# Two graph layers on eight cores: new orders, PSUM banks and engines, f32 scores, paired layer-2 weights

## The chip, the cores and the metric

One Trainium2 chip, all 8 NeuronCores. Each core takes 4 of the 32 samples and works alone: no core waits for another. TensorE (PE) multiplies into PSUM (8 banks of 512 f32 columns over 128 partitions); VectorE (DVE) and ScalarE (ACT) read PSUM; GpSimd (POOL) works only on SBUF here; SyncE (SP) issues the transfers. The metric is device time in microseconds of the slowest core, from launch to end; the profile's span is a little shorter, from the first to the last instruction of a core.

## The reference

Input x is (32, 256, 256): 32 samples of 256 tokens with 256 features; adj is one 256x256 graph for all. Two residual layers:

```python
h = maximum(layernorm(x), 0)
q, k, v = (split_heads(h @ W.T + b) for each of q, k, v)   # 8 heads of 32
scores = q @ k.T / sqrt(32), -inf where adj == 0
x = x + softmax(scores) @ v, heads joined, @ Wo.T + bo
h = maximum(layernorm(x), 0)
mi, mj = h @ Wi.T, h @ Wj.T                                # W = [Wi, Wj]
x = x + deg * (mi + b) + adj @ mj                          # deg = adj.sum(axis=1)
```

All is float32. Q and K have large spread, so scores need nearly full f32 precision.

## The kernel before

All is in `graph_layers`, with one instruction list written by hand for each engine (block.sync, gpsimd, scalar, vector, tensor). A sample n has two token tiles t and two feature chunks c of 128. Semaphores count what is finished; an instruction list is a sequence of calls such as `scores(1, 0, (7, 3, 0, 1), freed=...)`, and `freed` names the semaphores that say that a bank's last reader is done. An engine takes its list strictly in order, so a call that waits holds everything behind it.

Precision is kept by splitting an operand into a high part (f32r, rounded) and a low part (the rest). A product is then three passes (`PASSES`: HI·HI, HI·LO, LO·HI) of f32r products.

For sample n the work is, in order:

- DVE takes statistics of X (`gather_1`, `moments_1`), POOL the inverse deviation (`scale_1`, with pow), DVE or POOL the normalised XN (`norm_1`).
- PE transposes XN (`turn_input`); ACT writes relu's high part HT (`input_hi`), DVE the low part (`input_lo`).
- PE projects Q, K (by feature) and V (by token) (`project_q`, `project_k`, `project_v`, 12 products each, L761 and L769). ACT writes Q's and K's high part with the bias (`q_hi`, `k_hi`, L302), DVE the low part (`q_lo`, `k_lo`, L507), DVE copies V (L530).
- `scores(n, c)` (L808) makes the scores of 4 heads: 24 products of 32 rows, four row strips of the array side by side, into four banks.
- For a head, DVE adds the mask, scales and takes the row minimum of the negated scores (`row_minima`, L542); ACT exponentiates with the row sum (`exps`, L320).
- For a pair of heads, PE transposes the probabilities into two banks (`turn_probs`, L832), ACT copies 1024 columns to PT (`copy_probs`, L329). PT has one buffer for all samples: ACT waits for `weigh` of the sample before.
- `weigh(n, c)` (L843) multiplies PT with V in plain f32, four column strips side by side. Denominators are inverted (`denominators`), spread over the heads' columns (`spread_reciprocals`, L557), transposed on PE (`turn_denominators`) and copied by ACT (`copy_denominators`); DVE multiplies (`normalise`), ACT and POOL (DVE for the last sample) split (`attended_hi`, `attended_lo`), PE projects (`project_out`, L769), DVE adds the input (`add_input`, L578).
- Layer 2: DVE and POOL take statistics (`gather_2`, `moments_2`, `scale_2`), DVE norms (`norm_2`), PE transposes (`turn_hidden`), ACT and DVE split (`hidden_hi`, `hidden_lo`). `neighbours` (Wj) and `own` (Wi) are 12 products of 256 columns each on PE; ACT and DVE split the former (`neighbours_hi`, `neighbours_lo`), DVE adds the latter times the degree (`add_own`); `aggregate` multiplies with the adjacency (L888), DVE adds (`add_aggregate`), SP stores.

The last sample goes through the end by halves (t = 0, 1). Weights are loaded with 1 KB runs, and each is split by ACT (`weight_hi`, L285) and POOL or DVE (`weight_lo`). `keep_busy` (L751) issues products of zeros on PE at the start (10 and 4) and at four places later (2, 1, 1, 1). The places in the lists that the prediction speaks of:

```python
            weight_hi('v')              # scalar, L356, ahead of
            k_hi(0, 0, bank=0)          # L357
            gather_1(1)                 # vector, L624, ahead of
            input_lo(0, 0, bank=0)      # L625
```

Of the kernel before, what the change touches and what calls it, by code (L numbers as in the profile page):

```python
# [20 lines left out]
PASSES = ((HI, HI), (HI, LO), (LO, HI))  # L21


def graph_layers(nc, x, weights, biases, bias_rows, adjacency, ident, out):
# [11 lines left out]
    x_t = x.rearrange("b (t p) f -> b p t f", p=P)  # L42
    out_t = out.rearrange("b (t p) f -> b p t f", p=P)

    with ExitStack() as ctx:
# [62 lines left out]
        w_hi, w_lo = ({w: sem(f"{part}_{w}") for w in "qkvoij"} for part in ("w_hi", "w_lo"))
        zeros_set, adj_turned, mask_ok, deg_ok, deg_bias_ok = (
            sem(n) for n in ("zeros_set", "adj_turned", "mask_ok", "deg_ok", "deg_bias_ok"))  # L110
        bn1_ok, mv1_ok, rs1_ok, xn1_ok, ht_mm, hthi_ok, ht_ok = (
            sem(n) for n in ("bn1_ok", "mv1_ok", "rs1_ok", "xn1_ok", "ht_mm", "hthi_ok", "ht_ok"))
        q_mm, qhi_ok, q_ok, k_mm, khi_ok, k_ok, v_mm, v_ok = (
            sem(n) for n in ("q_mm", "qhi_ok", "q_ok", "k_mm", "khi_ok", "k_ok", "v_mm", "v_ok"))
# [897 lines left out]
```

## Time and profile before

| | |
|---|---|
| time, median of 3 runs | 99.25 us (98.66 to 100.68) |
| profiled execution: time | 99.52 us |
| its span (slowest core, core 3) | 97.6 us (the cores: 94.6 to 97.6) |
| busy: PE, DVE, ACT, POOL | 83.0, 69.9, 68.5, 35.0 us |
| loads / stores | 3.61 MB / 1.05 MB a core |

Busy time of PE overstates its work, since its products overlap in the pipeline; the pitch from one call's start to the next is the better measure, and in the rows below starts are read for that. A row's last bracket or column says how long the engine idled before it and who released it. Lines are those of the kernel before.

### The profile page before, as it was taken

What the parts mean: (1) busy time and instruction counts of PE and PEld (TensorE: products, weight loads), DVE (VectorE), ACT (ScalarE), POOL (GpSimd) and SP (SyncE); (2) the same over time, 40 slices, a digit from 0 to 9 for tenths busy, and PEclk for the clock granted to TensorE, in tenths of its full rate; (3) what the DMA queues carried; (4) which work ended last, traced back from release to release, by engine and by line L of the source; (5) the groups of instructions that cost most, each with busy time, mean ns of one, the idle gap of its engine ahead of it and who ended that gap; (6) DMA issues with size and microseconds to landing.
All of it is one profiled execution on the core that took longest, in us unless ns stands there. A gap on an engine that the chain in (4) does not pass through costs nothing.

```text
span 97.6 us, 2711 instructions; the slowest of 8 cores (94.6 to 97.6 us)
## 1 busy us (share of the span) xinstructions
PE 83.0 (85%) x982; PEld 71.3 (73%) x982; DVE 69.9 (72%) x247; ACT 68.5 (70%) x191; POOL 35.0 (36%) x45
## 2 busy tenths in 40 slices
PE   5945390789996999997999899996999999999980
PEld 5924380579985987786989669895668974999880
DVE  0241808999959468969789993699498767869571
ACT  5015017547999999969999999999969997421310
POOL 1069315889989400005223000505305180065000
PEclk9999998557999999999999999999999999999999
DMA  2889898200000000000000000000300000030303
GB/s 57 152 213 214 173 310 288 71 7 3 0 3 0 0 7 0 0 7 0 0 0 7 3 0 7 0 0 0 114 0 3 7 0 0 0 107 7 107 7 107
DMA packets 4830, 4.84 MB, mean 50 GB/s; under 512 B 464, under 2 KB 4688, under 8 KB 4816
## 3 DMA queue, kind: packets, MB, share of 16 engines
q1 hardware_dynamic: 4816, 4.66, 17.6%
q8 instruction: 8, 0.13, 0.6%
q14 instruction: 6, 0.05, 0.2%
HBM read 3.61 MB, written 1.05 MB: 48 GB/s over the span
## 4 chain that ended last, share of the span: by engine, by line
PE 54%; DVE 18%; DMA 10%; issue 8%; SPq 4%; ACT 3%; DVEq 0%; ACTq 0%
PE banks L769 20%; PE banks L761 11%; DMA raw_v<-in_weights 10%; PE banks L843 6%; PE banks L817 6%; DVE PR L542 5%; PE banks L832 5%; PE banks L777 4%; SPq L168 4%; PE banks L888 2%; DVE XN L480 2%; DVE bn L469 1%; DVE HT L498 1%; ACT MJ L350 1%; DVE GT L498 1%
## 5 line engine op out<-in xcount | busy, mean ns | idle before, releaser
L320 ACT ACTIVATE PR<-PR,MN 128x256 f32<-128x256 f32 x64 | 31.8, 509 | 1.6 <-DVE MN L542 1.6
L542 DVE CUSTOM_DVE_ANT_0 PR<-banks,mask 128x256 f32<-128x256 f32 x64 | 23.2, 417 | 2.2 <-PE banks L817 2.1
L329 ACT ACTIVATE PT<-banks 128x1024 f32<-128x1024 f32 x16 | 16.0, 1020 | 0.1
L320 ACT ACTIVATION_READ_ACCUMULATOR PR<-PR,MN 128x1 f32 x64 | 12.9, 201 | 0.0
L244 POOL TENSOR_TENSOR OT<-OF,OT 128x512 fp32r<-128x512 f32 x3 | 3.9, 1286 | 22.0 <-ACT OT L339 22.0
L761 PE MATMUL banks<-HT,split_k 128*128 128x256 f32 x48 | 8.0, 320 | 3.3 <-DVE HT L498 3.3
L832 PE MATMUL banks<-idn,PR 64*128 64x64 f32 x256 | 10.8, 228 | 0.0
L250 POOL TENSOR_TENSOR X<-X,deg_bias 128x512 f32<-128x512 f32 x4 | 5.1, 1284 | 15.3 <-DVE X L578 15.3
L777 PE MATMUL banks<-idn,XN 128*128 128x128 f32 x32 | 5.9, 300 | 5.5 <-DVE K L507 3.2
L832 PEld LDWEIGHTS banks<-idn,PR 64*128 64x128 f32 x256 | 9.1, 139 | 2.0 <-issue 0.6
L469 DVE BATCH_NORM_STATS2 bn<-X 128x6 f32<-128x256 f32 x16 | 6.1, 414 | 5.5 <-DMA X<-in_x 5.5
L761 PEld LDWEIGHTS banks<-HT,split_k 128*128 128x128 f32 x48 | 7.1, 221 | 4.0 <-issue 2.4
L777 PEld LDWEIGHTS banks<-idn,XN 128*128 128x128 f32 x32 | 3.7, 150 | 7.0 <-issue 6.8
L817 PE MATMUL banks<-K,Q 32*128 32x256 f32 x192 | 8.5, 312 | 0.0
L755 PE MATMUL banks<-zeros 128*128 128x128 f32 x38 | 7.6, 359 | 1.0 <-DVE zeros L617 1.0
L843 PE MATMUL banks<-PT,V 128*32 128x256 f32 x128 | 8.1, 384 | 0.0
L480 DVE TENSOR_SCALAR XN<-X,mv,rs 128x256 f32<-128x256 f32 x12 | 5.5, 488 | 3.6 <-POOL rs L210 3.6
L817 PEld LDWEIGHTS banks<-K,Q 32*128 32x128 f32 x192 | 6.8, 201 | 1.5 <-issue 0.7
L755 PEld LDWEIGHTS banks<-zeros 128*128 128x128 f32 x38 | 6.7, 264 | 1.1 <-DVE zeros L617 1.0
L210 POOL TENSOR_TENSOR rs<-ve,minus_half 128x2 f32<-128x2 f32 (+1 forms) x10 | 6.8, 680 | 0.8
L769 PE MATMUL banks<-split_o,OT 128*128 128x256 f32 x48 | 6.5, 283 | 0.6 <-issue 0.6
L769 PE MATMUL banks<-split_j,GT 128*128 128x256 f32 x48 | 6.6, 286 | 0.3 <-DVE GT L498 0.2
(67 smaller groups left out, 155.0 us busy)
## 6 DMA issues: line engine op xcount, KB each, us to landing
X<-in_x SPq DMA_DIRECT2D x3, 256.0 KB, 6.3
rows<-in_bias_rows SPq DMA_DIRECT2D x1, 384.0 KB, 10.2
X<-in_x SPq DMA_DIRECT2D x2, 128.0 KB, 3.0
raw_k<-in_weights SPq DMA_DIRECT2D x1, 256.0 KB, 4.7
raw_q<-in_weights SPq DMA_DIRECT2D x1, 256.0 KB, 5.0
adj_i<-in_adjacency SPq DMA_DIRECT2D x1, 256.0 KB, 7.5
raw_v<-in_weights SPq DMA_DIRECT2D x1, 256.0 KB, 9.7
raw_o<-in_weights SPq DMA_DIRECT2D x1, 256.0 KB, 9.0
```

Source lines behind the costliest of these rows:

```text
L320: done = act.activation(PR[n][:, h, t], PR[n][:, h, t], ACT.Exp, scale=-1.0, bias=MN[n][:, h, t:t + 1], accum_out=DEN[n][:, h, t:t + 1])
L329: act.activation(PT[:, u], banks[:, bank:bank + 2], ACT.Copy).then_inc(pt_ok, 1)
L469: done = dve.bn_stats(bn[:, i], src[:, i])
L480: done = dve.tensor_scalar(dst[:, i], src[:, i], mv[:, i, 0:1], rs[:, i:i + 1], ALU.subtract, ALU.mult)
L542: done = dve.tensor_tensor_reduce(out=PR[n][:, h, t], in0=by_tile(bank, None)[:, t], in1=mask[:, t], scale=-SCALE, scalar=3e38, op0=ALU.ad ...
L755: pe.matmul(banks[:, bank, :P], zeros[:], zeros[:], start=True, stop=True)
L761: done = pe.matmul(dst[:, N * i:N * i + N], w[:, u, k, P * k_out:P * k_out + P], src[:, v, k], start=(m == 0), stop=(m == len(products) - 1))
L769: done = pe.matmul(by_tile(bank, t)[:, i], src[:, u, k, tokens(tile)], w[:, v, k], start=(m == 0), stop=(m == len(products) - 1))
L777: done = pe.transpose(in_chunks(bank, t)[:, c, P * i:P * i + P], src[:, tile, P * c:P * c + P], idn[:])
L817: done = pe.matmul(by_tile(banks_of_heads[a], None)[:, t], Q[n][rows_a, u, c, tokens(t)], K[n][rows_a, v, c], start=(m == 0), stop=(m == l ...
L832: done = pe.transpose(banks[:, bank + g, at_col:at_col + P // 2], PR[n][rows_g, h, t, tokens(k)], idn[rows_g, rows_g])
L843: done = pe.matmul(in_chunks(bank, None)[HD * a:HD * a + HD, c].rearrange("p (t g i) -> p t g i", t=TT, g=2), V[n][:, k, HD * h:HD * h + H ...
```

## The change

- Layouts: x, weights, adjacency and the output lie in tiles in memory, so that each partition reads 2 KB (4 KB for Wj and Wi together) in one run. X[0] is one transfer instead of two halves, the other loads get another order, and the output is written into X instead of the raw weights' buffers.
- Q and K are kept in one f32 buffer each; `scores` makes one f32 product a head and tile (8 a call) instead of three f32r ones (24). The low parts of Q and K are gone; ACT or DVE adds the bias in the one copy.
- Wj and Wi lie side by side: `second_layer` makes products of 512 columns, 6 a tile, into one bank a tile, in place of `neighbours` and `own`. Their two halves are split by one ACT and one POOL instruction.
- PT has two buffers.
- Copies move between engines: 7 of 16 `copy_probs` to DVE, as well as Q of sample 1, K of sample 3, `copy_denominators(1)`, `attended_hi(1)`, `hidden_hi(0)`. POOL takes `norm_2` of samples 0 and 2 and the spread of samples 1 and 2, and gives `norm_1(2)` and Q's low weights to DVE, taking V's.
- All orders and PSUM banks are new. The layer-2 products of all samples come after the last scores. Zeros are multiplied only at the start (16 products).
- Many semaphores are split by sample, which has no instruction of its own.

The diff, cut to its core:

```diff
-        Q = two("Q", [P, 2, FC, N], F32R)
-        K = two("K", [P, 2, FC, N], F32R)
+        Q = two("Q", [P, FC, N])
+        K = two("K", [P, FC, N])
...
-        PT = sb("PT", [P, PAIRS, 2, 2 * N])
+        PT = two("PT", [P, PAIRS, 2, 2 * N])
...
+load(X[0][:], x[0], x_loaded[0])
+load(idn[:], ident, ident_loaded)
+load_weight("k", K_W)
+load_weight("q", Q_W)
+load(bias_cols[:], biases, bias_loaded)
+load(adj_i[:], adjacency[0], adj_loaded)
+load(X[1][:], x[1], x_loaded[1])
+load_weight("v", V_W)
+load(rows[:], bias_rows.rearrange("(a s f) -> a s f", a=1, s=3).to_broadcast([P, 3, D]), rows_loaded)
+load_weight("o", O_W)
+load(X[2][:], x[2], x_loaded[2])
+load(raw_ji[:], weights[:, J_W:I_W + 1], weight_loaded["ji"])
+load(X[3][:], x[3], x_loaded[3])
+load(adjT_i[:], adjacency[1], adjT_loaded)
...
 # gpsimd, order
 scale_1(0, 0)
 scale_1(0, 1)
-weight_lo('k')
-weight_lo('q')
+weight_lo("k")
 scale_1(1)
+weight_lo("v")
 add_out_bias(0)
 add_out_bias(1)
-weight_lo('o')
-weight_lo('i')
 scale_1(2)
-norm_1(2)
-add_out_bias(2)
-weight_lo('j')
 scale_1(3)
 norm_1(3)
+weight_lo("o")
+add_out_bias(2)
 add_out_bias(3)
+second_layer_lo()
+spread_reciprocals(1)
 attended_lo(0)
 add_deg_bias(0)
+spread_reciprocals(2)
 scale_2(0)
+norm_2(0)
 attended_lo(1)
+attended_lo(2)
 add_deg_bias(1)
 scale_2(1)
-attended_lo(2)
+scale_2(2)
+norm_2(2)
 add_deg_bias(2)
-scale_2(2)
-add_deg_bias(3)
 scale_2(3, 0)
 scale_2(3, 1)
+add_deg_bias(3)
...
 # scalar, new order
+weight_hi("k")
+input_hi(0, 0, bank=5)
+input_hi(0, 1, bank=4)
+weight_hi("q")
+copy_k(0, 0, bank=7)
+copy_q(0, 0, bank=0)
+copy_k(0, 1, bank=1)
+weight_hi("v")
+copy_q(0, 1, bank=1)
 exps(0, 0)
 exps(0, 1)
+input_hi(1, bank=1)
 exps(0, 2)
 exps(0, 3)
 exps(0, 4)
 exps(0, 5)
 exps(0, 6)
+copy_k(1, bank=2)
 exps(0, 7)
+input_hi(2, bank=0)
+copy_probs(0, 1, (2, 3))
+copy_probs(0, 0, (4, 5))
+weight_hi("o")
+copy_q(2, bank=1)
+second_layer_hi()
 exps(1, 0)
 exps(1, 1)
 exps(1, 2)
+copy_k(2, bank=2)
+input_hi(3, bank=0)
+copy_probs(0, 3, (1, 2))
+copy_denominators(0, bank=5)
 exps(1, 3)
 exps(1, 4)
 exps(1, 5)
 exps(1, 6)
 exps(1, 7)
 exps(2, 0)
+attended_hi(0)
 exps(2, 1)
 exps(2, 2)
 exps(2, 3)
 exps(2, 4)
+copy_probs(1, 3, (4, 5))
+copy_q(3, bank=1)
 exps(2, 5)
 exps(2, 6)
 exps(2, 7)
+copy_probs(2, 1, (4, 5))
+copy_probs(2, 2, (2, 3))
+copy_denominators(2, bank=6)
 exps(3, 0)
 exps(3, 1)
 exps(3, 2)
 exps(3, 3)
 attended_hi(2)
+copy_probs(3, 0, (0, 1))
 exps(3, 4)
+copy_probs(3, 1, (2, 3))
 exps(3, 5)
 exps(3, 6)
 exps(3, 7)
+neighbours_hi(0, pair=(0, 1))
+copy_probs(3, 2, (5, 6))
 copy_denominators(3, bank=4)
 attended_hi(3, 0)
 attended_hi(3, 1)
+hidden_hi(1, bank=6)
+hidden_hi(2, bank=5)
+neighbours_hi(1, pair=(6, 7))
+hidden_hi(3, 0, bank=0)
+neighbours_hi(2, pair=(4, 5))
+hidden_hi(3, 1, bank=3)
+neighbours_hi(3, 0, pair=(1, 1))
+neighbours_hi(3, 1, pair=(7, 7))
...
 # vector, new order
 dve.memset(zeros[:], 0.0).then_inc(zeros_set, 1)
 gather_1(0, 0)
+moments_1(0, 0)
 gather_1(0, 1)
 moments_1(0, 1)
 norm_1(0, 0)
 norm_1(0, 1)
+input_lo(0, 0, bank=5)
+input_lo(0, 1, bank=4)
+weight_lo("q")
+degrees()
 gather_1(1)
+mask_edges()
 moments_1(1)
+row_minima(0, 0, bank=3)
 norm_1(1)
+row_minima(0, 1, bank=6)
+row_minima(0, 2, bank=5)
+row_minima(0, 3, bank=4)
+row_minima(0, 4, bank=2)
+row_minima(0, 5, bank=7)
+row_minima(0, 6, bank=0)
 gather_1(2)
+input_lo(1, bank=1)
 moments_1(2)
+copy_v(0, bank=6)
+row_minima(0, 7, bank=3)
+norm_1(2)
 gather_1(3)
+moments_1(3)
...
-        for m, (u, v) in enumerate(PASSES):
-            for a in range(HC):
-                rows_a = slice(HD * a, HD * a + HD)
-                done = pe.matmul(by_tile(banks_of_heads[a], None)[:, t], Q[n][rows_a, u, c, tokens(t)],
-                                 K[n][rows_a, v, c], start=(m == 0), stop=(m == len(PASSES) - 1))
+        for a in range(HC):
+            rows_a = slice(HD * a, HD * a + HD)
+            done = pe.matmul(by_tile(banks_of_heads[a], None)[:, t], Q[n][rows_a, c, tokens(t)],
+                             K[n][rows_a, c], start=True, stop=True)
     done.then_inc(s_mm, 1)
 
...
+def second_layer(n, t=None, pair=(0, 1), freed=()):
+    if n == 0:
+        pe.wait_ge(w_lo["ji"], 1)
+    pe.wait_ge(gt_ok[n], own_left(n, last(t)))
+    await_readers(freed)
+    for tile in tiles(t):
+        products = [(k, u, v) for k in range(FC) for u, v in PASSES]
+        for m, (k, u, v) in enumerate(products):
+            done = pe.matmul(banks[:, pair[tile]], GT[n][:, u, k, tokens(tile)],
+                             split_ji[:, v, k].rearrange("p w f -> p (w f)"),
+                             start=(m == 0), stop=(m == len(products) - 1))
+    done.then_inc(ji_mm, 1)
...
 # tensor, new order
+keep_busy(16, bank=0)
+turn_input(0, 0, bank=5)
+turn_input(0, 1, bank=4)
+project_k(0, 0, bank=7)
+project_q(0, 0, bank=0)
+project_k(0, 1, bank=1)
+scores(0, 0, (3, 6, 5, 4))
+project_q(0, 1, bank=1, freed=((k_ok[0], 2),))
+turn_input(1, bank=1, freed=((q_ok[0], 2),))
+scores(0, 1, (2, 7, 0, 3))
+project_v(0, bank=6, freed=((min_ok, 2),))
+turn_probs(0, 0, (4, 5), freed=((min_ok, 4),))
+project_k(1, bank=2)
+project_q(1, bank=7)
+turn_input(2, bank=0)
+turn_probs(0, 1, (2, 3), freed=((k_ok[1], 1),))
+turn_probs(0, 2, (6, 7), freed=((q_ok[1], 1),))
+project_q(2, bank=1)
+scores(1, 0, (4, 5, 6, 7), freed=((pt_ok[0][0], 1), (pt_ok[0][2], 1),))
+turn_input(3, bank=0)
+project_k(2, bank=2)
+scores(1, 1, (3, 1, 4, 5), freed=((min_ok, 10), (q_ok[2], 1),))
+weigh(0, 0, bank=6, freed=((min_ok, 11),))
+project_v(1, bank=7, freed=((min_ok, 12),))
+turn_probs(0, 3, (1, 2), freed=((k_ok[2], 1), (min_ok, 14),))
+turn_probs(1, 0, (3, 4), freed=((min_ok, 15),))
+turn_denominators(0, bank=5, freed=((min_ok, 16),))
+scores(2, 0, (0, 1, 2, 7), freed=((v_ok, 2), (pt_ok[0][3], 1),))
+weigh(0, 1, bank=6)
+project_k(3, bank=5, freed=((r_ok[0], 1),))
+project_q(3, bank=1, freed=((min_ok, 18),))
+scores(2, 1, (3, 4, 0, 2), freed=((min_ok, 19),))
+turn_probs(1, 1, (6, 7), freed=((of_ok, 1),))
+turn_denominators(1, bank=3, freed=((min_ok, 21),))
+turn_probs(1, 2, (4, 5), freed=((min_ok, 22),))
+project_out(0, bank=6, freed=((pt_ok[1][1], 1),))
+turn_probs(1, 3, (4, 5), freed=((pt_ok[1][2], 1),))
+project_v(2, bank=7)
+turn_probs(2, 0, (4, 5), freed=((pt_ok[1][3], 1),))
+scores(3, 0, (0, 2, 6, 1), freed=((x1_ok, 1),))
+project_v(3, bank=7, freed=((v_ok, 3),))
+turn_probs(2, 1, (4, 5), freed=((pt_ok[2][0], 1),))
+weigh(1, 0, bank=0, freed=((min_ok, 25),))
+turn_probs(2, 2, (2, 3), freed=((r_ok[1], 1),))
+turn_probs(2, 3, (4, 5), freed=((pt_ok[2][1], 1),))
+turn_denominators(2, bank=6, freed=((min_ok, 27),))
+weigh(1, 1, bank=0)
+scores(3, 1, (1, 2, 3, 6), freed=((r_ok[2], 1), (min_ok, 28),))
+weigh(2, 0, bank=5, freed=((pt_ok[2][3], 1),))
+weigh(2, 1, bank=5)
+turn_hidden(0, bank=4)
+turn_probs(3, 0, (0, 1), freed=((min_ok, 29),))
+project_out(1, bank=7)
+turn_probs(3, 1, (2, 3), freed=((min_ok, 31),))
+project_out(2, bank=5)
+second_layer(0, pair=(0, 1), freed=((pt_ok[3][0], 1),))
+turn_probs(3, 2, (5, 6), freed=((x1_ok, 3),))
+turn_probs(3, 3, (2, 3))
+weigh(3, 0, bank=7)
+turn_denominators(3, bank=4)
+weigh(3, 1, bank=7)
+turn_hidden(1, bank=6)
+aggregate(0, bank=3)
+turn_hidden(2, bank=5)
+project_out(3, 0, bank=2)
 project_out(3, 1, bank=4)
+second_layer(1, pair=(6, 7))
+second_layer(2, pair=(4, 5), freed=((x1_ok, 5),))
+turn_hidden(3, 0, bank=0, freed=((mib_ok, 1),))
+aggregate(1, bank=2)
+turn_hidden(3, 1, bank=3)
+second_layer(3, 0, pair=(1, 1))
+second_layer(3, 1, pair=(7, 7))
 aggregate(2, bank=6)
+aggregate(3, 0, bank=0)
+aggregate(3, 1, bank=3)
```

## Rows read from the trace of the kernel before

**Rows 1.** The page: busy time of each engine, and DMA packets by size.

```profile
PE 83.0 (85%) x982; PEld 71.3 (73%) x982; DVE 69.9 (72%) x247; ACT 68.5 (70%) x191; POOL 35.0 (36%) x45
...
DMA packets 4830, 4.84 MB, mean 50 GB/s; under 512 B 464, under 2 KB 4688, under 8 KB 4816
```

**Rows 2.** The table by stage: stretch, length, busy us (count) of each engine.

```profile
22.00:79.00 57.00, 54.09 (x749) 46.19 (x749) 46.21 (x187) 54.62 (x165) 19.65 (x20) 0.99 0.02 7
79.00:97.60 18.60, 15.54 (x152) 13.20 (x148) 12.33 (x30) 6.48 (x13) 4.13 (x8) 1.00 0.13 44
```

**Rows 3.** The timeline of the start: start us, us, engine, instruction, idle before.

```profile
4.81 0.43 DVE L469 BATCH_NORM_STATS2 bn<-X 128x6 f32<-128x256 f32 x1 [1.33 <-DMA X<-in_x]
...
11.43 0.95 PE L761 MATMUL banks<-HT,split_k 128*128 128x256 f32 x6 [2.24 <-DVE HT L498]
...
14.33 0.63 ACT L285 ACTIVATE split_v<-raw_v 128x512 fp32r<-128x512 f32 x1 [5.56 <-DMA raw_v<-in_weights]
...
17.78 1.09 PE L777 MATMUL banks<-idn,XN 128*128 128x128 f32 x4 [3.23 <-DVE K L507]
...
22.12 0.51 ACT L320 ACTIVATE PR<-PR,MN 128x256 f32<-128x256 f32 x1 [1.58 <-DVE MN L542]
```

**Rows 4.** The table by stage again, with clock, DMA share and GB/s last.

```profile
7.50:10.00 2.50, 1.30 (x10) 1.14 (x10) 0.41 (x2) 1.18 (x3) 2.44 (x2) 1.00 0.98 205
...
12.50:15.00 2.50, 2.04 (x18) 1.83 (x16) 0.01 (x1) 0.67 (x2) 0.17 (x1) 1.00 0.95 319
...
17.50:20.00 2.50, 2.22 (x24) 1.93 (x28) 2.50 (x9) 1.29 (x4) 2.37 (x2) 0.50 0.17 56
```

**Rows 5.** The timeline of the end: PE, ACT and DVE.

```profile
69.42 0.98 PE L817 MATMUL banks<-K,Q 32*128 32x256 f32 x24
...
77.58 0.50 ACT L320 ACTIVATE PR<-PR,MN 128x256 f32<-128x256 f32 x1
...
78.07 3.01 ACT L329 ACTIVATE PT<-banks 128x1024 f32<-128x1024 f32 x3
...
94.57 0.90 DVE L615 TENSOR_TENSOR raw_j<-banks,raw_j 128x256 f32<-128x256 f32 x2
```

**Rows 6.** The groups of instructions by form: busy us, mean ns of one.

```profile
L542 DVE CUSTOM_DVE_ANT_0 PR<-banks,mask 128x256 f32<-128x256 f32 x64 | 23.2, 417 | 2.2 <-PE banks L817 2.1
...
L507 DVE SCALAR_TENSOR_TENSOR K<-banks,bias_cols,K 128x256 fp32r<-128x256 f32 x8 | 3.6, 475 | 0.2 <-ACT K L302 0.2
...
L302 ACT ACTIVATE K<-banks,bias_cols 128x256 fp32r<-128x256 f32 x8 | 3.4, 461 | 0.4 <-PE banks L761 0.4
...
L227 POOL TENSOR_SCALAR XN<-X,mv,rs 128x256 f32<-128x256 f32 x4 | 5.0, 1257 | 0.5 <-POOL rs L210 0.5
```

**Rows 7.** The timeline of PE in the middle: one line a call, starts give pitches.

```profile
35.46 0.71 PE L832 MATMUL banks<-idn,PR 64*128 64x64 f32 x16
36.10 0.66 PE L777 MATMUL banks<-idn,RDX 128*128 128x128 f32 x4
...
38.18 1.93 PE L843 MATMUL banks<-PT,V 128*32 128x256 f32 x32
...
60.21 1.68 PE L769 MATMUL banks<-split_i,GT 128*128 128x256 f32 x12
61.82 0.98 PE L817 MATMUL banks<-K,Q 32*128 32x256 f32 x24
62.73 1.20 PE L888 MATMUL banks<-MJ,adjT_r 128*128 128x256 f32 x8
```

**Rows 8.** The timeline of DVE in the middle.

```profile
34.86 0.43 DVE L557 COPY RDX<-RD 128x512 f32<-128x512 f32 x1
...
57.79 0.68 DVE L530 TENSOR_TENSOR V<-banks,rows 128x512 f32<-128x512 f32 x1
58.39 0.68 DVE L563 TENSOR_TENSOR OF<-banks,RS 128x512 f32<-128x512 f32 x1
...
66.78 0.93 DVE L557 COPY RDX<-RD 128x512 f32<-128x512 f32 x1
```

More of the change, by code:

```diff
@@ L50, in sem, with each, two @@
             return ctx.enter_context(nc.semaphore(name))
-        raw = {w: sb(f"raw_{w}", [P, FC, D]) for w in "qkvoij"}
-        split = {w: sb(f"split_{w}", [P, 2, FC, D], F32R) for w in "qkvoij"}
+        def each(name, shape, dt=F32):
+            return [sb(f"{name}_{n}", shape, dt) for n in range(B)]
+        def two(name, shape, dt=F32):
+            buffers = [sb(f"{name}_{i}", shape, dt) for i in range(2)]
+            return [buffers[n % 2] for n in range(B)]
+        raw = {w: sb(f"raw_{w}", [P, FC, D]) for w in "qkvo"}
+        split = {w: sb(f"split_{w}", [P, 2, FC, D], F32R) for w in "qkvo"}
+        raw_ji = sb("raw_ji", [P, 2, FC, D])
+        split_ji = sb("split_ji", [P, 2, FC, 2, D], F32R)
         bias_cols = sb("bias_cols", [P, 2 * FC])
@@ L108, in graph_layers @@
[L108 to L114, printed above, removed]
@@ L126, in entered @@
+        pt_ok = [[sem(f"pt_ok_{i}_{u}") for u in range(PAIRS)] for i in range(B)]
         def entered(n, t=1):
@@ L199, in _ @@
+            load(adjT_i[:], adjacency[1], adjT_loaded)
+            for n in range(B - 1):
+                store(n)
+            store(B - 1, 0)
+            store(B - 1, 1)
             sp.wait_ge(stored, N_DMA * (B - 1 + TT))
@@ L361, in _, with neighbours_hi @@
-            k_hi(0, 1, bank=3)
-            input_hi(1, bank=0)
-            weight_hi('i')
-            weight_hi('j')
+                before(act, ji_mm, n)
+                act.activation(GT[n][:, HI, :, tokens(t)], in_chunks(bank, t), ACT.Relu).then_inc(gthi_ok[n], 1)
+            def neighbours_hi(n, t=None, pair=(0, 1)):
+                act.wait_ge(ji_mm, left(n, last(t)))
+                before(act, a_mm, n)
+                act.activation(MJ[n][:, HI, span(t)], one_a_tile(pair, t)[:, :, 0], ACT.Copy).then_inc(mjhi_ok[n], 1)
@@ L831, in turn_probs @@
                                 at_col = N * (h % 2) + P // 2 * (TT * k + t)
-                                done = pe.transpose(banks[:, bank + g, at_col:at_col + P // 2],
+                                done = pe.transpose(banks[:, pair[g], at_col:at_col + P // 2],
                                                     PR[n][rows_g, h, t, tokens(k)], idn[rows_g, rows_g])
@@ L856, in project_out @@
                     pe.wait_ge(w_lo["o"], 1)
-                pe.wait_ge(ot_ok, left(n, last(t)))
+                pe.wait_ge(ot_ok[n], own_left(n, last(t)))
                 await_readers(freed)
@@ L932, in _ @@
-            turn_denominators(1, bank=1, freed=((pt_ok, 8),))
-            weigh(1, 0, bank=2)
-            weigh(1, 1, bank=2)
-            turn_probs(2, 0, bank=5, freed=((min_ok, 22), (min_ok, 23),))
-            neighbours(0, bank=1, freed=((r_ok, 2),))
-            turn_probs(2, 1, bank=3, freed=((min_ok, 21),))
-            own(0, bank=2, freed=((of_ok, 2),))
-            scores(3, 0, (0, 5, 6, 7), freed=((pt_ok, 9), (v_ok, 4), (min_ok, 24),))
-            aggregate(0, bank=1)
-            project_out(1, bank=2, freed=((mib_ok, 1),))
@@ L951, in _ @@
-            turn_probs(3, 1, bank=4, freed=((of_ok, 3), (min_ok, 29),))
-            keep_busy(1, bank=6, freed=((min_ok, 30),))
-            own(1, bank=7)
-            project_out(2, bank=6)
-            neighbours(1, bank=7, freed=((mib_ok, 2),))
-            turn_probs(3, 2, bank=2, freed=((pt_ok, 13),))
-            turn_probs(3, 3, bank=0)
-            turn_denominators(3, bank=4, freed=((pt_ok, 14),))
-            weigh(3, 0, bank=5)
-            weigh(3, 1, bank=5)
-            aggregate(1, bank=7)
```

594 lines of the change are left out of this document (237 added, 357 removed).

## The prediction

> **What bounds it now.** I read the page's shares first: PE, DVE, ACT and POOL are busy 85, 72, 70 and 36% of the span, so by its average none is the limit [rows 1]. The table by stage splits this [rows 2]: up to 22 us the chip fills up; from 22 to 79 ACT is busy 54.6 of 57 us and PE 54.1, DVE 46.2; after 79 ACT falls to 6.5 of 18.6 while PE keeps 15.5. Three stages with three limits.
>
> The start in order of time [rows 3]: PE gets its first K projection at 11.43, after 2.24 us idle, because DVE takes sample 1's statistics ahead of HT's low part. ACT then stands 5.56 us at the split of V's weights until raw_v has landed at 14.33; behind it in ACT's queue stand the copies of K and Q, and behind those PE, 3.23 us idle before 17.78. The first exponential is at 22.12. The second table by time [rows 4] shows what else this costs: at 17.5 to 20 PE's granted clock is 0.50 (1.2 GHz). It also shows DMA 98% busy for 205 GB/s where 1 KB reads run, and 95% for 319 GB/s where the 3 KB reads of `rows` run; nearly all packets are under 2 KB [rows 1].
>
> The end in order of time [rows 5]: the last scores start at 69.42 and take 0.91; the last exponential and three PT copies are over at 81.1; DVE's last add ends at 95.47.
>
> **Loads after the change.** ACT has 68.5 us. Seven of 16 PT copies go to DVE, 1.0 us each [rows 5]: -7.0; four half copies of Q and K at 0.42 [rows 6]: -1.7; one denominator copy and two high parts at about 0.6: -1.8. That leaves 58.0.
>
> DVE has 69.9. The low parts of Q and K vanish: 16 at 0.45 (K's eight are 3.6 us [rows 6]), -7.1. Two second norms and two spreads go to POOL, about -3.0; one first norm comes back, +0.9. DVE reads 512 columns of PSUM at a pitch of 0.60 [rows 8] and 256 at 0.36 (23.2 us for 64, with mask [rows 6]), so a PT copy of 1024 costs 1.08 to 1.20; ACT does it in 1.0, the lower bound. I take 1.13: seven are +7.9. Q and K halves (four at 0.42) +1.7, three more copies at 0.6 +1.8. Sum 72.1: DVE becomes the fullest of the three.
>
> PE: a scores call is 24 f32r products in 0.91 us, 0.038 each [rows 7]; it becomes 8 f32 ones. The only f32 products of 256 columns today are those of `weigh`: 16 products show as 32 records in 1.9 us [rows 7], 0.06 a record, four column strips side by side. Sixteen records are then 0.95, nearly as now. Lower bound: eight at 0.038, 0.3. Upper bound: four row strips one after the other, 16 records at four times 0.06, 3.8. I take 0.95: `weigh` is the nearest row, and today's row strips overlap as its column strips do.
> The Trainium skill (FP8 and Floating Point Precision, TensorE Precision Notes) says that true FP32 takes four passes through the array. The row shows two records a product, not how many passes each holds. By the page a call would be 32 passes in place of 24, an estimate of 1.21 us by today's pitch, and the eight calls 2.1 us longer in sum than by the row.
>
> The second layer: `neighbours` and `own` are 24 products of 256 columns a sample, twelve in 1.61 us [rows 7]; side by side they are 12 of 512. Bounds 1.6 (the weight load sets the pitch) and 3.2 (the columns do); I take 2.6, nearer the upper since the columns are as many as before: -0.6 a sample. A sample today costs PE 1.8 (three transpose calls), 4.8 (projections), 1.8 (scores), 2.6 (turn_probs), 1.9 (weigh), 1.5 (project_out), 3.2 and 1.1 (aggregate), 18.7; four less 2.4 are 72.4. The five keep-busy products left out later on lay in PE's waits and cost nothing.
>
> PT in two buffers removes ACT's wait for the `weigh` of the sample before. ACT is 96% full there, so that wait is worth nothing by itself.
>
> **The walk.** I lay the new queues side by side: each instruction starts when its engine is free and its last releaser done (0.05 to 0.2 us hand-over). Pitches: exponentials of a head 0.98 [rows 5], row minimum 0.7 [rows 6], the rest as above, a norm on POOL 2.5 (two tiles of 1.26 [rows 6]).
>
> Start: X[0] lands whole at about 4.5 (its second half is there at 4.81 today [rows 3]) and HT's low part is done at 9.05, as nothing stands before it. K, Q, K of the first chunks follow to 11.6, and with the low parts gone the first scores at 11.65. DVE must first pass degrees, X[1]'s statistics and the mask; adj now comes ahead of X[1]; row minimum (0,0) begins at 12.8. ACT still stands at V's weights ahead of copy_q(0,1). I put raw_v at 12.5, between 10 (all at 319 GB/s in place of 205) and 14.3 (no faster). First exponential at 14.0, at the latest 16.3: 6 to 8 us earlier.
>
> From there ACT sets the time: head 1 waits until 15.8 (DVE norms sample 1 before its row minimum), the other heads, two input copies and K's copy run to 25.0, two PT copies to 27.0; they free banks for scores(1,0) at 27.4. PE idles 13.4 to 15.2 and 18.9 to 20.6 meanwhile.
>
> From 27.4 PE's own queue sets it. Up to the end of scores(3,1) it holds six scores calls (5.7), six projections (9.4), a transpose of input (0.6), four half weighs (3.8), three denominators (1.8), nine turn_probs (5.8) and one project_out (1.5): 28.6 us, and 1 us of waits for PT copies: 57.0, where it was 70.33. ACT and DVE have some 37 and 39 us of work between the first scores and here, 45 us, so they follow.
>
> Behind the last scores PE has more left than before, since the second layers of all four samples now stand there: weigh 3.8, five transposes 2.9, turn_probs 2.6, project_out 4.4, second layers 10.4, aggregates 4.4: 28.5 us against some 24. With 0.3 of waits the last aggregate ends at 85.7. DVE has 21 us after its last row minimum at 61.7, so it follows too; its last add ends at 86.15. From there before has 2.1 us to its span's end and 1.9 to its time (97.6 and 99.52): 90.2. Before, PE idles 2.9 of 57 us in the middle stage [rows 2]; my walk leaves 1.3 in 58, so I add 0.8, half of what lies between: **91.0**. The profiled 99.52 lies 0.3% above the median of 99.25.
>
> What covers the free edits: POOL's norms of samples 0 and 2 take 2.5 us in place of 0.8, ready at 57.2 and 70.2, and PE asks at 58.9 and 72.0; beyond that cover each us late is one on PE. Loading X[0] in one piece costs its first half 1 us, hidden behind raw_k, which ACT awaits anyway.
>
> **Rivals.**
> 1. An f32 product is worth four f32r ones: 32 at 0.038, 1.21 a call. PE sets the time, so eight times 0.26 count: 93.1. For it speaks that two records are the least that the trace shows, against it the 0.06 of `weigh`.
> 2. DVE becomes the bound with its old idle share. It was busy 46.2 of 57 us in the middle [rows 2]; from 12.8 it has 72.1 - 5 = 67 us left, at 81% 82.8 us: last add 95.6, time 99.6, no change. For it: its copies slow down when POOL works, the same RDX copy took 0.43 at 34.86 and 0.93 at 66.78, where POOL was adding [rows 8], and POOL gets more work. Against: its old idle time was mostly waiting for ACT, which has 10 us less.
> The Trainium skill (SBUF — State Buffer, Who interferes with whom) says that a DVE copy in its two-port mode and GpSimd lock each other out of shared ports. The two RDX rows agree with that.
> 3. The other side: row strips do not overlap in f32. A call takes 3.8 us, the eight 23 more: 114. The sign turns at 91.0 + 8 (p - 0.95) = 101.5, p = 2.3 us. Against it: today's f32r strips do overlap.
> 4. The start stays: raw_v at 14.3 and adj no earlier, first exponential at 16.3, 2.3 us later, or the clock falls again in the two early gaps (before, PE had idled 3.23 us; these are 1.8 and 1.7), about 1.5: 93.3, with both 94.8.
>
> **How the numbers follow.** Forecast 0.55, its own range 87.5 to 94 (second layers at 1.6 or 3.2 a sample are 4.0 less or 2.4 more, the start 1 either way). Rival 1 0.14, rival 4 0.14; all these are faster: 0.83. Rival 2 0.10, of which 0.01 beyond 2%; rival 3 0.07. So faster by over 2% (about what a measurement of this kernel can tell from no change) 0.83, within 0.09, slower 0.08. The range takes the first three cases with their bounds: down to 91.0 less 4.0 (second layer at its lower bound) is 87.0; up to rivals 1 and 4 together, 93.1 + 3.8 = 96.9, so 97.0.
>
> **What would show it.** First exponential near 14 and no wait of ACT for raw_v ahead of K's copy; scores calls of 0.95 or 1.2; last scores at 57; PE over 95% busy from 27 on; PT copies of 1.1 on DVE; a pitch of 0.22 for second-layer products. Wrong if scores calls exceed 2 us, or if PE shows gaps of several us behind PT copies or norms.

## The result and the profile after

The changed kernel takes 95.28 us (median of four runs, 95.11 to 96.13), the kernel before 98.95 beside it: a ratio of 0.967, 95% interval 0.957 to 0.978. It is faster, as forecast, and 95.28 lies in the range of 87 to 97, but it gained 3.7 us where 91.0 meant 8.3. The profiled run took 95.11 us with a span of 93.2 on its slowest core.

Each run lists the span of all eight cores, and the time is that of the slowest plus some 1.85 us. The median core went from 95.3 to 92.4 us. Below, "median core" is that median over the runs that a comparison uses; it is steadier than the time, which one core decides. Ratios, medians and the times of the experiments leave out slow executions (over 1.5% above the kernel's fastest, or with one die behind the other).

Page of the kernel after: busy time of each engine and DMA packets by size [rows 1].

```profile
PE 82.7 (89%) x864; PEld 67.4 (72%) x864; DVE 76.6 (82%) x241; ACT 60.5 (65%) x176; POOL 38.0 (41%) x48
...
DMA packets 2749, 4.82 MB, mean 52 GB/s; under 512 B 432, under 2 KB 816, under 8 KB 2736
```

The loads were forecast as ACT 58.0 and DVE 72.1. ACT came out at 60.5; DVE has 4.5 us more than its list, and the start shows where some of them are. The timeline of the start of the kernel after [rows 3], all engines (start us, us, engine, instruction, idle before):

```profile
6.91 1.26 POOL L240 TENSOR_TENSOR split_k<-raw_k,split_k 128x512 fp32r<-128x512 f32 x1
6.97 1.35 DVE L488 TENSOR_SCALAR XN<-X,mv,rs 128x256 f32<-128x256 f32 x1 [0.46 <-POOL rs L211]
...
12.18 1.15 PE L841 MATMUL banks<-K,Q 32*128 32x256 f32 x16
...
12.72 0.62 ACT L308 ACTIVATE split_v<-raw_v 128x512 fp32r<-128x512 f32 x1
...
13.43 1.28 POOL L240 TENSOR_TENSOR split_v<-raw_v,split_v 128x512 fp32r<-128x512 f32 x1
...
14.23 1.91 DVE L488 TENSOR_SCALAR XN<-X,mv,rs 128x256 f32<-128x256 f32 x2
...
14.66 1.32 POOL L254 TENSOR_TENSOR X<-X,rows 128x512 f32<-128x512 f32 x1
...
14.70 0.50 ACT L343 ACTIVATE PR<-PR,MN 128x256 f32<-128x256 f32 x1
...
16.28 0.63 PE L803 MATMUL banks<-idn,XN 128*128 128x128 f32 x4 [2.05 <-DVE XN L488]
...
16.86 0.51 ACT L343 ACTIVATE PR<-PR,MN 128x256 f32<-128x256 f32 x1 [1.08 <-DVE MN L548]
```

ACT's split of V's weights at 12.72 waits for no DMA (before: 5.56 us), and the first exponential is at 14.70, 7.4 us earlier. But twice a norm on DVE lies beside a long instruction of POOL and takes 1.35 us for one tile or 1.91 for two; the norm at 6.11, with no such instruction beside it, takes 0.41 for one tile, that at 23.44 takes 0.74 for two. Behind the second stand row minimum (0,1), ACT's second head (1.08 us idle at 16.86) and PE's transpose (2.05 us idle).

The table by stage of the kernel after [rows 2, 4] (stretch, length, busy us of PE, PEld, DVE, ACT, POOL, then clock, DMA share, GB/s):

```profile
22.00:60.00 38.00, 35.64 (x472) 29.07 (x476) 34.74 (x123) 32.72 (x100) 17.66 (x18) 1.00 0.01 2
...
17.50:20.00 2.50, 2.50 (x20) 1.85 (x13) 2.09 (x15) 2.50 (x10) 0.00 (x0) 0.50 0.03 7
```

PE is now the fullest in the middle (94%), not ACT; and after the gap ahead of 16.28 its granted clock is 0.50 (1.2 GHz) for a while, as before.

PE's timeline in the middle and at the end, and DVE's last adds [rows 5, 7]:

```profile
28.69 1.15 PE L841 MATMUL banks<-K,Q 32*128 32x256 f32 x16
29.77 0.66 PE L803 MATMUL banks<-idn,XN 128*128 128x128 f32 x4
...
32.40 1.15 PE L841 MATMUL banks<-K,Q 32*128 32x256 f32 x16 [0.55 <-DVE MN L548]
...
38.46 1.15 PE L841 MATMUL banks<-K,Q 32*128 32x256 f32 x16 [0.56 <-DVE V L538]
...
47.75 1.64 PE L795 MATMUL banks<-split_o,OT 128*128 128x256 f32 x12 [0.47 <-DVE PT L557]
...
60.45 1.93 PE L867 MATMUL banks<-PT,V 128*32 128x256 f32 x32
...
67.29 2.96 PE L899 MATMUL banks<-split_ji,GT 128*128 128x512 f32 x12
70.18 1.21 PE L855 MATMUL banks<-idn,PR 64*128 64x64 f32 x32
...
77.57 5.77 PE L899 MATMUL banks<-split_ji,GT 128*128 128x512 f32 x24
83.17 0.38 PE L803 MATMUL banks<-idn,XN 128*128 128x128 f32 x2
...
87.90 2.27 PE L912 MATMUL banks<-MJ,adjT_r 128*128 128x256 f32 x16
...
89.38 1.34 DVE L643 TENSOR_TENSOR X<-banks,X 128x512 f32<-128x512 f32 x3
```

From start to start a scores call takes 1.08 us, the first sample's second layer 2.89, the next two together 5.60. PE has three waits of about half a microsecond here, a fourth of 0.48 at 45.88. Beside the walk of the prediction:

| stretch | forecast | after | all edits (last but one run) |
|---|---|---|---|
| to scores(1,0) | 27.4 | 28.69 | 26.95 |
| on to the end of scores(3,1) | 29.6 | 31.76 | 31.14 |
| on to the end of the last aggregate | 28.7 | 29.72 | 29.44 |
| on to the end of the span | 2.6 | 3.03 | 3.17 |
| added for further waits | 0.8 | | |
| sum, the span | 89.1 | 93.2 | 90.7 |

Every stretch missed, by 1.3, 2.2, 1.0 and 0.4 us; the 0.8 that the prediction added behind its walk makes up for some of it, and 4.1 us remain. The table's core is the slowest. In the same run `scores(1, 0)` starts at 26.6 to 28.7 us on the eight cores, at 27.85 in the median; from there to the start of the last scores every core takes 30.5 to 30.7 us, and from there to its end 33.8 to 34.2. So the cores differ in their start alone. The experiments ask why.

### The profile page after: what moved, and what is told of

Its sections match the earlier page's. It is cut to its first block, busy times and chain, and to the rows that moved or that the text cites. A ratio compares the mean times of both kernels' runs of the same rounds, so it can differ in the third digit from the quotient of the medians.

```text
span 93.2 us, 2429 instructions; the slowest of 8 cores (91.2 to 93.2 us)
## 1 busy us (share of the span) xinstructions
PE 82.7 (89%) x864; PEld 67.4 (72%) x864; DVE 76.6 (82%) x241; ACT 60.5 (65%) x176; POOL 38.0 (41%) x48
## 4 chain that ended last, share of the span: by engine, by line
PE 60%; DVE 24%; issue 8%; ACT 3%; POOL 1%; DVEq 0%; ACTq 0%; POOLq 0%
PE banks L795 10%; PE banks L787 9%; PE banks L841 9%; PE banks L867 7%; PE banks L781 7%; PE banks L899 6%; PE banks L855 6%; DVE PR L548 5%; PE banks L803 4%; DVE XN L488 3%; DVE HT L509 3%; DVE MJ L626 2%; ACT HT L320 2%; DVE OT L591 1%; PE banks L912 1%
## 5 line engine op out<-in xcount | busy, mean ns | idle before, releaser
L899 PE MATMUL banks<-split_ji,GT 128*128 128x512 f32 x48 | 11.8, 397 | 0.0
L351 ACT ACTIVATE PT<-banks 128x1024 f32<-128x1024 f32 x9 | 9.1, 1024 | 2.9 <-PE banks L855 2.7
L209 POOL TENSOR_SCALAR ve<-mv 128x2 f32<-128x2 f32 (+1 forms) x10 | 2.3, 227 | 20.9 <-DVE mv L483 20.9
L841 PE MATMUL banks<-K,Q 32*128 32x256 f32 x128 | 9.6, 414 | 1.2 <-DVE V L538 0.6
L899 PEld LDWEIGHTS banks<-split_ji,GT 128*128 128x128 f32 x48 | 8.8, 188 | 2.0
L557 DVE COPY PT<-banks 128x1024 f32<-128x1024 f32 x7 | 8.5, 1221 | 1.3 <-PE banks L855 1.3
L795 PEld LDWEIGHTS banks<-split_v,HT 128*128 128x128 f32 x48 | 7.0, 222 | 1.5 <-issue 1.4
L488 DVE TENSOR_SCALAR XN<-X,mv,rs 128x256 f32<-128x256 f32 x10 | 6.7, 696 | 1.6 <-POOL rs L211 1.6
L224 POOL TENSOR_SCALAR XN<-X,mv,rs 128x256 f32<-128x256 f32 x6 | 7.6, 1268 | 0.7 <-POOL rs L211 0.7
L795 PE MATMUL banks<-split_v,HT 128*128 128x256 f32 x48 | 7.8, 320 | 0.0
```

The source lines that it names most:

```text
L351: act.activation(PT[n][:, u], banks[:, pair[0]:pair[1] + 1], ACT.Copy).then_inc(pt_ok[n][u], 1)
L488: done = dve.tensor_scalar(dst[:, i], src[:, i], mv[:, i, 0:1], rs[:, i:i + 1], ALU.subtract, ALU.mult)
L557: dve.tensor_copy(PT[n][:, u], banks[:, pair[0]:pair[1] + 1]).then_inc(pt_ok[n][u], 1)
L795: done = pe.matmul(by_tile(bank, t)[:, i], src[:, u, k, tokens(tile)], w[:, v, k], start=(m == 0), stop=(m == len(products) - 1))
L841: done = pe.matmul(by_tile(banks_of_heads[a], None)[:, t], Q[n][rows_a, c, tokens(t)], K[n][rows_a, c], start=True, stop=True)
L899: done = pe.matmul(banks[:, pair[tile]], GT[n][:, u, k, tokens(tile)], split_ji[:, v, k].rearrange("p w f -> p (w f)"), start=(m == 0), st ...
```

## The experiments

**Is PE's queue the limit, and what is "side by side" worth?** Two edits change PE's work alone (the diffs from here on are shortened).

```diff
-  pe.matmul(banks[:, pair[tile]], GT[..], split_ji[:, v, k] (512 columns))
+  for w in (0, 1): pe.matmul(banks[:, pair[tile], D*w:D*w+D], GT[..], split_ji[:, v, k, w])
```

> The changed kernel with one edit: the second layer's 12 products of 512 columns a sample are 24 of 256 again, in the same banks and at the same places of TensorE's queue. In the changed kernel's trace a sample takes 2.8 to 2.9 us, against 3.2 in the kernel before. Theory 1 (from 27 us on TensorE's own queue sets the time, so each product there counts in full): four samples by 0.35 to 0.4 us, so 1.4 to 1.6 us slower, 96.8. Rival theory 2 (TensorE is full only because it fills the time while others are late; what sets the end is VectorE's queue or its hand-overs to TensorE): within 0.4 us of the changed kernel.

Measured: a ratio of 0.970 to the kernel before (0.954 to 0.986, from two executions), median core 92.25: no difference to the changed kernel that these runs can tell. Neither theory had the reason. PE's timeline of this run:

```profile
69.24 2.96 PE L900 MATMUL banks<-split_ji,GT 128*128 128x256 f32 x24
72.13 1.21 PE L855 MATMUL banks<-idn,PR 64*128 64x64 f32 x32
```

24 products of 256 columns take 2.89 us from start to start, as the 12 of 512 do: 0.12 and 0.24 each. So this run doesn't tell the theories apart, but it prices the edit: nothing. The kernel before was hardly slower here; two lines of its own timeline at the end:

```profile
85.45 1.67 PE L769 MATMUL banks<-split_j,GT 128*128 128x256 f32 x12
86.95 1.56 PE L769 MATMUL banks<-split_i,GT 128*128 128x256 f32 x12
```

The next call starts 1.50 us after the first of these. Over its four samples the eight calls have pitches of 1.40 to 1.61 us, 12.2 in sum, where the changed kernel takes 11.4. The prediction's 1.61 ([rows 7], from 60.21 to 61.82) is the longest of the eight. The 0.8 us saved in all four samples can't come from the wider products, as the split run takes 11.4 too; one call in place of two is what is left.

The other edit: Q and K as F32R tiles, nothing else.

> The changed kernel with Q and K kept in f32r, so that a scores call is 8 products of one pass each. Left out: the low parts of Q and K, so the scores are only as exact as f32r is. A call should fall from 1.07 us to about 0.35 (8 products at the 0.038 of the three-pass calls of the kernel before). Theory 1 (TensorE sets the time): seven to eight calls by 0.7 us, less what VectorE then holds back (it is busy 82% of the span): 2.5 to 5 us faster, 90 to 93. Rival theory 2 (VectorE and its hand-overs set the time): under 1 us faster.

Measured: 0.945 (0.933 to 0.957), 92.6 us, median core 89.45. PE's timeline:

```profile
50.47 0.51 PE L841 MATMUL banks<-K,Q 32*128 32x256 f32 x8
50.91 1.68 PE L795 MATMUL banks<-split_v,HT 128*128 128x256 f32 x12
...
57.33 1.93 PE L867 MATMUL banks<-PT,V 128*32 128x256 f32 x32
```

A call now takes 0.44 us. Between the start of scores(1,0), here 29.10, and the end of scores(3,1) lie 28.2 us in place of 31.76: of six calls by 0.63, 3.8 us, 3.5 arrive. Theory 1 holds in that stretch. In the start the two calls brought nothing: `scores(1, 0)` starts at 27.2 to 29.1 on the eight cores, beside 26.6 to 28.7.

**Does POOL slow DVE, and does it count?**

```diff
-  weight_lo("v"); add_out_bias(0); add_out_bias(1); scale_1(2); scale_1(3); norm_1(3); weight_lo("o")
+  pool.wait_ge(xn1_ok[1], own_entered(1)); weight_lo("v"); scale_1(2); scale_1(3); norm_1(3); weight_lo("o")
+  add_out_bias(0); add_out_bias(1)
```

> The changed kernel with GpSimd's work moved out of the way of VectorE's norm of sample 1: the low part of V's weights waits until that norm is done, and the output bias of samples 0 and 1 is added after the norm of sample 3. In the changed kernel the norm of sample 1 took 1.91 us at 14.23 with GpSimd working beside it, 0.74 at 23.44 without. Theory 2 (slow-downs of VectorE by GpSimd delay the row minima and the exponentials behind them): the norm falls to 0.75 us, second exponential 1.1 us earlier, time 0.7 to 1.1 us shorter. Rival: the norm stays slow for another reason, or ScalarE's queue takes the gain back before 27 us (V's low part is 2.7 us later and delays the projection of V): within 0.3 us.

Measured: 0.956 (0.944 to 0.968), 94.3 us, median core 90.8, 1.6 less than the changed kernel. DVE and POOL in its timeline:

```profile
15.55 0.73 DVE L489 TENSOR_SCALAR XN<-X,mv,rs 128x256 f32<-128x256 f32 x2
...
16.36 1.28 POOL L240 TENSOR_TENSOR split_v<-raw_v,split_v 128x512 fp32r<-128x512 f32 x1 [3.13 <-DVE XN L489]
```

The norm takes 0.73. From the first K projection to `scores(0, 1)` six of eight cores take 5.8 us; in the changed kernel's run seven take 6.95 to 7.0. So this norm is worth 1.2 us, and 0.3 more come behind the last scores (33.6 us in place of 33.9); how, no run shows. PE's gap ahead of its transpose is 0.9 us in place of 2.05, and 37 of 40 core records have a mean clock of 0.99 or more (34 of 64 in the changed kernel's). The clock isn't what shortens the median core: among the records at 0.99 or more alone it is 90.6 beside 92.3. The other norm shows the same without an edit: in the changed kernel's run three of eight cores have the second norm done ahead of POOL's part of K (0.41 us, first K projection at 8.2 to 8.9), five beside it (1.35, at 9.5 to 9.9). In this run it is undisturbed on six of eight cores, and with both norms out of POOL's way on most of them `scores(1, 0)` starts at 26.0 us in the median (27.85 in the changed kernel's).

```diff
   row_minima(0, 3, bank=4)
+  degree_bias()
...
-  turned_adjacency()
   spread_reciprocals(0)
-  degree_bias()
...
   copy_probs(1, 0, (3, 4))
+  turned_adjacency()
```

> The changed kernel with two pieces of VectorE's work taken out of the stretch ahead of row minimum (1,0): the degree bias goes behind row minimum (0,3), where VectorE waits 0.41 us for scores, the cast of the turned adjacency behind the PT copy of pair (1,0), where it waits 0.51. In the changed kernel they took 1.77 and 0.62 us beside GpSimd's work and row minimum (1,0) began at 30.69, 1.5 us after its scores. Theory 2: row minimum (1,0) at about 29.9, TensorE's wait of 0.55 us ahead of scores (1,1) gone: 0.4 to 0.6 us shorter. Rival: the next wait (copy of V of sample 1, ahead of scores (2,0)) swallows it: within 0.2 us.

Measured: 0.973 (0.964 to 0.981), median core 92.55: nothing in the time. In the trace of core 2 it did what was meant:

```profile
17.68 0.61 DVE L472 TENSOR_SCALAR deg_bias<-rows,deg 128x256 f32<-128x256 f32 x2
...
30.07 0.42 DVE L548 CUSTOM_DVE_ANT_0 PR<-banks,mask 128x256 f32<-128x256 f32 x1 [1.31 <-PE banks L841]
...
31.81 1.15 PE L841 MATMUL banks<-K,Q 32*128 32x256 f32 x16
```

The wait of 0.55 is gone, and from scores(1,0) to the end of scores(3,1) lie 31.0 us, 0.7 less. The next wait didn't swallow it. The start did, in part: the degree bias, 0.61 us at 17.68, now stands ahead of a row minimum that had waited only 0.41. The run with all edits, below, shows this with the clock at 0.99 or more on every core: from the start of `scores(0, 1)` to that of `scores(1, 0)` a core takes 11.87 us there, without the zeros too, and 11.45 in the run with POOL's work moved, and from there to the last scores 30.0 to 30.1 in place of 30.5 to 30.8. So the start takes back 0.4 of some 0.5 us. Besides, 34 of 40 core records of this run had a mean clock below 0.99, more than in the changed kernel (30 of 64), and cores at a lower clock are longer there (92.95 beside 92.3).

**The clock.**

```diff
   project_q(0, 1, bank=1, ...)
+  keep_busy(8, bank=2)
   turn_probs(0, 0, (4, 5), ...)
+  keep_busy(2, bank=2, freed=((min_ok, 5),))
```

> The changed kernel once more, unedited, as the base of this group: 95.3 within 0.6. Median span of a core 92.6, as in its first runs.

> The changed kernel with products of zeros in TensorE's two early gaps: 8 behind the projection of Q's second chunk, where TensorE stood 2.05 us before 16.28, and 2 ahead of the projection of sample 1's K. In the changed kernel the granted clock fell to 0.50 at 17.5 to 20, after the first gap, on half of the cores; the cores whose mean clock was 0.99 or more had a median span of 92.35 us, those at 0.97 to 0.98 93.2, and the kernel's time is that of the slowest. Theory A (the fall follows from the gap, and costs): nearly all cores at 0.99 or more, median span 92.3, the slowest core 0.5 to 1 us shorter, time about 94.5. Rival B (the low clock lies beside waits, for ScalarE and for HT of sample 1, and costs nothing; or the clock falls elsewhere): within 0.3 us of the changed kernel.

Measured: the unedited kernel 96.0 us (0.961, 0.953 to 0.969), median core 92.4; with the zeros 94.9 (0.952, 0.945 to 0.959), median core 92.45. All 40 core records are at 0.99 or more, the slowest core is 93.1 us long in place of 94.2, and the median core gains nothing. Theory A, for the slowest core alone; the two ratios' intervals overlap.

**What the parts bring alone, in the kernel before.**

```diff
-  weight_hi('v'); k_hi(0, 0); q_hi(0, 0); q_hi(0, 1); weight_hi('o'); k_hi(0, 1)
+  k_hi(0, 0); q_hi(0, 0); q_hi(0, 1); k_hi(0, 1); weight_hi('v'); weight_hi('o')
...
-  gather_1(1); input_lo(0, 0); input_lo(0, 1); ... weight_lo('v'); norm_1(1); ... k_lo(0, 1)
+  input_lo(0, 0); input_lo(0, 1); gather_1(1); ... norm_1(1); ... k_lo(0, 1); weight_lo('v')
```

> The kernel before with the order of the start alone: ScalarE splits V's and O's weights behind the four first copies of Q and K instead of ahead of them, VectorE takes HT's low part ahead of sample 1's statistics and V's low part behind K's second chunk. Everything else, 1 KB reads too, stays. Theory 1 (the start's gain is the order's, since ScalarE's wait of 5.56 us for raw_v held K and Q): first scores at 14 to 15 in place of 17.78, time 2 to 3 us shorter than the kernel before. Rival (the middle, where ScalarE is busy 54.6 of 57 us, swallows it, since its splits and copies only change places): under 1 us shorter.

Measured: 1.012 (1.006 to 1.018), 1% longer, median core 97.0 beside 95.55 of the kernel before. Its timeline of PE, DVE and POOL, and the table by stage for 20 to 27.5 us:

```profile
14.99 1.00 PE L817 MATMUL banks<-K,Q 32*128 32x256 f32 x24
...
17.23 1.31 DVE L445 TENSOR_TENSOR split_v<-raw_v,split_v 128x512 fp32r<-128x512 f32 x1
...
17.94 1.72 POOL L233 TENSOR_TENSOR split_o<-raw_o,split_o 128x512 fp32r<-128x512 f32 x1
...
18.62 1.33 DVE L454 TENSOR_SCALAR mask<-adj_i 128x512 f32<-128x512 int32 x1
...
20.61 2.93 PE L761 MATMUL banks<-HT,split_k 128*128 128x256 f32 x12 [4.62 <-DVE HT L498]
21.13 0.40 DVE L542 CUSTOM_DVE_ANT_0 PR<-banks,mask 128x256 f32<-128x256 f32 x1
```

```profile
20.00:27.50 7.50, 6.89 (x35) 6.90 (x36) 6.29 (x24) 3.89 (x14) 7.09 (x7) 0.55 0.00 1
```

The first scores come 3.8 us earlier (18.79 before), but DVE's queue has X[2]'s statistics, V's low part and the mask ahead of the first row minimum, which stays where it was (21.13; 21.33 before). Two of these lie beside POOL's work here and take twice as long as in the kernel before, V's low part 1.31 us (0.69) and the mask 1.33 (0.57). PE's early idle time is now one piece of 4.62 us, and for the next 7.5 us its granted clock is 0.55. Both theories missed: these two orders alone only move the gap.

Q and K in f32 alone (no low parts, scores as in the changed kernel):

> The kernel before with Q and K in f32 alone: no low parts of them on VectorE (16 of 0.45 us), scores of 8 f32 products a call. Theory 1 (the stage where ScalarE sets the time takes nothing from a lighter VectorE; a scores call costs 1.07 in place of 0.91): the start 0.5 to 1 us earlier, the end 0.3 later, time within 1 us of the kernel before. Rival (hand-overs from VectorE to TensorE set the middle as well): 2 us or more shorter.

Measured: 0.994 (0.989 to 0.999), median core 95.8 beside 95.55. Theory 1; the scores calls take 1.08 us here too.

**The reads and the PT copies, undone in the changed kernel.** First the layouts in DRAM of the kernel before:

> The changed kernel with the layouts in DRAM of the kernel before: all reads and the writes of the result in rows of 1 KB (about 4,800 packets in place of 2,749). Theory 1 (the 2 KB rows bring raw_v to ScalarE in time; 319 to 349 GB/s in place of some 205): raw_v lands 2 to 3 us later, ScalarE stands at its split ahead of Q's second copy, first exponential at 16 to 17 in place of 14.7, time 1 to 2 us longer than the changed kernel (96.3 to 97.5 where that takes 95.3). Rival (what the DMAs bring is hidden behind the norms and projections of sample 0): within 0.4 us.

Measured: 0.966 (0.959 to 0.973), 96.2 us, beside 0.967 and 0.961 for the changed kernel: nothing in the time. The median core is 93.35, 0.95 more, but among the records at 0.99 or more it is 92.5 beside 92.3, so most of that goes with the clock (27 of 40 records lie below 0.99, 30 of 64 in the changed kernel's). Theory 1's wait came on one core of eight: in the profiled execution ACT stands 2.44 us at raw_v on core 1, on no core in the changed kernel's. The table by stage of this run:

```profile
7.50:10.00 2.50, 1.16 (x8) 0.77 (x7) 1.45 (x3) 1.27 (x4) 1.27 (x1) 1.00 0.97 237
```

Rows of 1 KB moved 237 GB/s here and 208 to 316 on the eight cores in this stretch; rows of 2 KB moved 248 to 306 in the changed kernel. So the 205 of [rows 4] were not simply the price of 1 KB.

Then the seven PT copies from DVE's queue back into ACT's:

> The changed kernel with all 16 PT copies on ScalarE again: seven go back there from VectorE, at about 1.0 us each, and VectorE loses 8.5 us. From 22 to 60 us ScalarE was busy 32.7 of 38 us and would have 5 to 6 more. Theory 1 (with ScalarE relieved TensorE's queue became the limit; with the copies back ScalarE is it again): 2 to 4 us slower, 97 to 99. Rival (VectorE is the limit, at 82% of the span, and gains by losing them): 1 us or more faster.

Measured: 1.012 (1.006 to 1.017), 100.5 us: 4 to 5 us longer than the changed kernel. PE's waits from 22 to 62 us, by line and releaser (total us, times, longest):

```profile
PE banks L795 <- ACT PT L351: 1.6, 1, 1.6
PE banks L841 <- ACT PT L351: 1.5, 2, 0.9
```

From the start of `scores(1, 0)` to that of the last scores every core takes 33.9 to 35.5 us in place of 30.5 to 30.7. DVE is 9 us lighter and the whole gain of the change is gone: theory 1, and against DVE as the bound.

**All edits together.** POOL's work out of the way (K's low part too, behind `xn1_ok[0]`), DVE's two pieces moved, four and four products of zeros.

> The changed kernel with what the runs so far point to: GpSimd's work out of the way of VectorE's first norms (as in the run before, and the low part of K's weights behind the norms of sample 0, of which the second took 1.35 us beside it in place of 0.41), the degree bias and the adjacency's cast in VectorE's waits, and 4 and 4 products of zeros in TensorE's early gaps. If these add up: 94.4 of the run with GpSimd's work moved, less 0.9, less 0.6 and some 0.5 for the slowest core's clock: 92.4; median span of a core 89.3 to 89.8. Rival (the later waits take the start's gain back): 94 or more.

Measured: 92.5 us (92.36 to 92.59), 0.930 (0.925 to 0.935), median core 90.3, all 48 core records at 0.99 or more. Of the start's 0.9 us for K's low part little can have come: the 16 products of zeros at the head of PE's queue end at 7.68 in this run, while the first norm is done at 5.71, so PE there can't use an earlier norm. Fewer zeros there were not tried. Last, the same without the zeros in the gaps:

> The kernel of the run before with all edits (92.52 us; all 48 core records at a mean clock of 0.99 or more, median span 90.3) without the products of zeros in the early gaps. Theory A (the zeros keep the clock up and with it the slowest core short; the median core owes them nothing): median span within 0.4 us of 90.3, but some cores at 0.98 with spans 1 to 2 us longer, and the time, which is that of the slowest core, 0.7 to 1.5 us longer, 93.2 to 94. Rival B (with VectorE's norm out of GpSimd's way the gaps are too short to matter): all cores at 0.99 or more and 92.5 again.

Measured: 94.1 us, 0.957 (0.932 to 0.982). The longest core's timeline:

```profile
20.30 1.85 PE L789 MATMUL banks<-HT,split_k 128*128 128x256 f32 x12 [1.86 <-DVE HT L511]
21.94 2.76 PE L789 MATMUL banks<-HT,split_q 128*128 128x256 f32 x12
```

Behind 1.86 us without work a projection takes 2.76 us in place of 1.60; from 22.5 to 25 this core's granted clock is 0.50. Of 24 core records 8 are at 0.98, with a median span of 92.05; the others 89.95. Theory A: eight products of zeros are worth 1.5 us of the kernel's time and nothing on the median core.

## Why the prediction was right and where it failed

**Right:** ACT's wait at V's weights is gone (14.0 forecast for the first exponential, 14.70 found); with seven PT copies moved PE's own queue sets the time from scores(1,0) on. The run with the copies back and the run with one-pass scores show the second. The first wait was not the start's only stall: with it gone alone, in the run with the order of the start, DVE's queue held the first row minimum where it was. Rival 2 (DVE the bound) and rival 3 (row strips that don't overlap) did not come, though rival 2's ground, DVE slowed by POOL, is what held the start back.

**The start, 27.4:** this step failed in its mechanism. It measures 28.69 on the slowest core, 27.85 on the median one. The prediction used POOL's effect on DVE only inside rival 2, as a load, and gave the start's norms their undisturbed price: the disturbance was put at nothing. With POOL's work moved the second norm gives 1.2 us back, and in that run, where the first is undisturbed on most cores too, the same point lies at 26.0 in the median. So the disturbance cost some 1.9 us, more than the miss: the rest of the walk was some 1.4 us too long, and 27.4 came as near as it did by luck. The Trainium skill (SBUF — State Buffer, Who interferes with whom) says that DVE in its two-port modes, which a `tensor_scalar` such as the norm can enter, contends with GpSimd for shared ports, and that whichever issues first keeps them for its whole instruction and blocks the other. The trace agrees as far as it goes: POOL's instruction at 6.91 began first and ended at 8.17, and DVE's norm of 6.97 ends 0.15 us behind it.

**The second layer, "I take 2.6 ... -0.6 a sample":** mis-sized. A sample measures 2.80 to 2.90 and took 2.9 to 3.2 from start to start before, so 0.2 a sample were gained. Four samples by 0.25: 1.0 us, the whole miss of the last stretch but one.

**Scores, "I take 0.95":** mis-sized; 1.08, between `weigh`'s row and rival 1's 1.21. Six calls by 0.13 are 0.8 of the 2.2 us in the middle. The estimate of 1.21 by the four passes of the Trainium skill (FP8 and Floating Point Precision, TensorE Precision Notes) is as far off on the other side; f32 costs 2.4 times the 0.44 of one f32r pass here.

**"and 1 us of waits for PT copies":** 2.06 us: one for a PT copy on DVE, one for a row minimum, one for V's copy, one put down to "issue". That is 1.06 of the 2.2. The 0.8 added later from the old idle share covers most of it in size, but names none of these waits. Weigh at 1.0 a half in place of 0.95 is 0.2; 0.1 is not accounted for.

**The end, 2.6:** 3.03, and why stays open. (The walk's 57.0, 28.5 and 0.3 add up to 85.8, where the prediction has 85.7.)

**Rival 4** came by half: raw_v was in time, and the clock fell in the first gap, on some cores. What it costs is not 1.5 us on every core: in the changed kernel the slowest core is 94.2 us long and 93.1 with the zeros, and the median core owes it nothing; the time takes the slowest.

With all edits 92.5 us are left, 1.5 above the 91.0. The second layer's 1.0 and the scores' 0.8 are still in it; the start, which ends 0.45 us ahead of the walk there, gives some back.
